# A graph network's edge sort: digit one-hot and values laid out column by column, the one-hot stationary in the placing matmuls

## The diff under test

The one-hot of the middle digit is stored column by column with its 16 digits adjacent, and `val` likewise, as [column, 16 payload rows, 16 digits]. In the product that makes `val`, the innermost axis is now the digit: `pw` is repeated along it, and `oh_j` is read adjacent. Placing makes `oh_t` the stationary operand and multiplies all 256 columns of `val` in one matmul, where two matmuls had halves of `val` stationary and 128 columns of `oh_t` moving. The result is therefore transposed: it goes to `vT` straight from `vv`, and the transpose is used for the destinations instead, in a function of its own. The steps stand 4/3 groups apart instead of 3/2.

```diff
--- before.py
+++ after.py
@@ -277,11 +277,11 @@
         pos_i = table("pos_i", [T], I32)
         dig_i = table("dig_i", [3, T], I32)
         dig = table("dig", [3, T], FP16)
-        oh_j = table("oh_j", [JS, T], FP16)
+        oh_j = table("oh_j", [T, JS], FP16)
         oh_w = table("oh_w", [BLK, T], FP16)
         pw = table("pw", [2, BLK, T], FP16)
         oh_t = table("oh_t", [2, PB, P], FP16)
-        val = table("val", [2, 2 * BLK, JS, PB], FP16)
+        val = table("val", [2, PB, 2 * BLK, JS], FP16)
         low = table("low", [P], FP32)
         vv = table("vv", [P], FP32)
         v_i = table("v_i", [P], I32)
@@ -403,8 +403,8 @@
             return k, tile - tile0[k]
 
 
-        step_at = lambda g, n: [i for i in range(n) if 1 + 3 * i // 2 == g]
-        stage_at = lambda n, j: 1 + 3 * n // 2 + 2 * j
+        step_at = lambda g, n: [i for i in range(n) if 1 + 4 * i // 3 == g]
+        stage_at = lambda n, j: 1 + 4 * n // 3 + 2 * j
         turn_groups = lambda k: max(groups0(k - 1) if k else 0,
                                     stage_at(len(pieces(tiles_of(k), PB)), 4) if k < CHUNKS else 0)
         nodes = lambda u: range(2 * u, min(2 * u + 2, BINS))
@@ -645,7 +645,9 @@
                     c.inc(v.tensor_copy(dig[:, :, 0:m], dig_i[:, :, 0:m]))
                     after(v, c)
                     for a, b in pieces(m, OB):
-                        c.inc(one_hot(oh_j[:, :, a:b], iota_b, dig[:, 1, a:b]))
+                        shape = [P, b - a, JS]
+                        c.inc(v.tensor_tensor(out=oh_j[:, a:b, :], in0=iota_l[:, 0:JS].unsqueeze(1).to_broadcast(shape),
+                                              in1=dig[:, 1, a:b].unsqueeze(2).to_broadcast(shape), op=ALU.is_equal))
                         c.inc(one_hot(oh_w[:, :, a:b], iota_b, dig[:, 2, a:b]))
                     after(v, c)
                     c.inc(v.tensor_tensor(
@@ -661,19 +663,21 @@
                                     in0=iota_l[:, :].unsqueeze(1).to_broadcast([P, b - a, P]),
                                     in1=dig[:, 0, a:b].unsqueeze(2).to_broadcast([P, b - a, P]),
                                     op=ALU.is_equal).then_inc(s_val, 1)
-                    shape = [P, 2 * BLK, JS, b - a]
+                    shape = [P, 2 * BLK, b - a, JS]
                     v.tensor_tensor(
-                        out=val[:, q % 2, :, :, 0:b - a],
-                        in0=pw[:, :, :, a:b].rearrange("p l w t -> p (l w) t").unsqueeze(2).to_broadcast(shape),
-                        in1=oh_j[:, :, a:b].unsqueeze(1).to_broadcast(shape), op=ALU.mult).then_inc(s_val, 1)
+                        out=val[:, q % 2, 0:b - a, :, :].rearrange("p t l j -> p l t j"),
+                        in0=pw[:, :, :, a:b].rearrange("p l w t -> p (l w) t").unsqueeze(3).to_broadcast(shape),
+                        in1=oh_j[:, a:b, :].unsqueeze(1).to_broadcast(shape), op=ALU.mult).then_inc(s_val, 1)
 
                 def slots(k):
                     v.wait_ge(s_low, k + 1)
                     after(v, c)
                     v.scalar_tensor_tensor(out=vv[:, :], in0=bank[4][:, P:2 * P], scalar=1024.0, in1=low[:, :],
                                            op0=ALU.mult, op1=ALU.add).then_inc(s_v, 1)
-                    v.wait_ge(s_v, k + 1)
-                    c.inc(v.tensor_copy(v_i[:, :], vv[:, :]))
+
+                def destinations(k):
+                    v.wait_ge(s_vt, k + 1)
+                    c.inc(v.tensor_copy(v_i[:, :], bank[2][:, 256:256 + P]))
                     after(v, c)
                     v.tensor_scalar(out=dst0[:, k % 2, :], in0=v_i[:, :], scalar1=8191, scalar2=None,
                                     op0=ALU.bitwise_and).then_inc(s_dst, 1)
@@ -865,6 +869,7 @@
                         values(i + 1)
                     pair(NEXT + i)
                 slots(0)
+                destinations(0)
                 incidences(0)
                 runs(0)
                 bins_one_hot(1)
@@ -906,6 +911,8 @@
                                 runs(k)
                         if n and g == stage_at(n, 0):
                             slots(k)
+                        if n and g == stage_at(n, 1):
+                            destinations(k)
                         if n and g == stage_at(n, 2):
                             rows_of_slots(k)
                         if n and g == stage_at(n, 3):
@@ -971,11 +978,9 @@
                     if a == 0 and k:
                         t.wait_ge(s_v, k)
                     for j in range(b - a):
-                        for l in range(2):
-                            ins = t.matmul(bank[4][:, l * P:(l + 1) * P],
-                                           val[:, q % 2, l * BLK:(l + 1) * BLK, :, j].rearrange("p w j -> p (w j)"),
-                                           oh_t[:, q % 2, j, :], start=(a == j == l == 0),
-                                           stop=(b == tiles_of(k) and j == b - a - 1 and l == 1))
+                        ins = t.matmul(bank[4][:, 0:2 * P], oh_t[:, q % 2, j, :],
+                                       val[:, q % 2, j, :, :].rearrange("p w j -> p (w j)"),
+                                       start=(a == j == 0), stop=(b == tiles_of(k) and j == b - a - 1))
                     ins.then_inc(s_plc, 1)
 
                 def turn(k):
@@ -1102,11 +1107,11 @@
                     a.activation(low[:, :], bank[4][:, 0:P], ACT.Copy).then_inc(s_low, 1)
 
                 def keep(k):
-                    a.wait_ge(s_vt, k + 1)
+                    a.wait_ge(s_v, k + 1)
                     if k == 0:
                         a.wait_ge(s_zero, 16 * 5)
                     a.activation(vT[:, k, :].rearrange("p (j w) -> p w j", w=BLK),
-                                 bank[2][:, 256:256 + P].rearrange("p (w j) -> p w j", j=JS), ACT.Copy).then_inc(s_vTs, 1)
+                                 vv[:, :].rearrange("p (w j) -> p w j", j=JS), ACT.Copy).then_inc(s_vTs, 1)
 
                 def hot(k, g):
                     u = group0[k] + g
```

## The program it belongs to

```python
edge_index = jnp.stack([src, dst])
h = jnp.maximum(_layernorm(x, axis=-1), 0.0)
# first layer, row = edge_index[0], col = edge_index[1], and one self edge of weight 2 per node
msg = h[col] * ew[:, None]
sums = segment_sum(msg, row, num_segments=n)
cnt = segment_sum(ones_like(ew), row, num_segments=n)
x = x + relu(concatenate([sums / maximum(cnt, 1), h], axis=1) @ kernel + bias)
# second layer: q, k, v per edge, exp of clipped scores, segment sums by row, residual and layer norm
```

## Baseline

| what | value |
|---|---|
| time, median of 3 runs | 4502.37 us (4500.02 to 4508.73) |
| the profiled execution: span | 4512.4 us |
| PE busy | 2530.1 us (56%) |
| VectorE busy | 3083.7 us (68%) |
| ScalarE busy | 2055.8 us (46%) |
| GpSimd busy | 3313.2 us (73%) |
| VectorE busy from 300 to 1900 us | 1042.73 of 1600 us |
| granted TensorE clock, mean | 0.626 |

### Profiler output for the unedited kernel

One profiled execution on the slowest core, in us unless ns is written; L12 is line 12 of the kernel. 1 busy time (PEld: TensorE's weight loads), 2 busy tenths in 40 slices (PEclk: granted clock), 3 DMA queues, 4 the chain that ended last, 5 costly groups with the idle time before them and its releaser, 6 DMA issues. The chain is left out here.

```text
span 4512.4 us, 77412 instructions
## 1 busy us (share of the span) xinstructions
PE 2530.1 (56%) x19172; PEld 2134.8 (47%) x19172; DVE 3083.7 (68%) x8516; ACT 2055.8 (46%) x5988; POOL 3313.2 (73%) x3364
## 2 busy tenths in 40 slices
PE   5645555545555545544355566665666666666662
PEld 3434444434444444443334555555555555555551
DVE  7766667666667667655376777777777777777777
ACT  4343553543553543654544444444444444444442
POOL 4777777777777777777747777777777777777774
PEclk9666666666666666665566665656555565556565
DMA  3433433433433433443534444444444444444444
GB/s 97 105 85 86 103 91 82 103 94 80 102 97 75 103 96 78 103 101 95 92 116 115 132 132 132 132 132 132 132 132 132 132 132 132 132 132 132 132 131 58
DMA packets 258610, 496.17 MB, mean 110 GB/s; under 512 B 73651, under 2 KB 168363, under 8 KB 258188
## 3 DMA queue, kind: packets, MB, share of 16 engines
q0 software_dynamic: 153968, 371.50, 31.9%
q1 hardware_dynamic: 96700, 116.10, 9.7%
q10 hardware_dynamic: 7520, 3.61, 0.3%
HBM read 471.43 MB, written 59.32 MB: 118 GB/s over the span
## 5 line engine op out<-in xcount | busy, mean ns | idle before, releaser
L550 POOL DMA_INDIRECT got<-hk_table,dst x1563 | 1626.9, 1041 | 507.5 <-issue 466.2
L1502 POOL DMA_INDIRECT kv<-kv_table,dst_i x1611 | 1527.7, 948 | 492.1 <-issue 488.5
L1022 PE MATMUL bank<-got,oh 128*128 x2187 | 593.8, 281 | 960.4 <-issue 401.1
L782 DVE TENSOR_TENSOR acc<-acc,bank 128x129 f32 x2187 | 634.8, 290 | 660.9 <-PE bank L1024 201.5
L1653 PE MATMUL bank<-q,ohT 128*128 x4833 | 558.4, 292 | 774.8 <-DVE prod L1522 729.3
L1653 PEld LDWEIGHTS bank<-q,ohT 128*128 128x128 bf16 x4833 | 440.2, 132 | 917.0 <-issue 525.8
L1663 PE MATMUL bank<-wv_s,oh_f 128*128 128x136 f32 x3222 | 813.3, 418 | 10.5 <-DVE wv_s L1543 10.5
L1022 PEld LDWEIGHTS bank<-got,oh 128*128 128x128 bf16 x2187 | 280.2, 128 | 1078.6 <-issue 914.6
L1663 PEld LDWEIGHTS bank<-wv_s,oh_f 128*128 128x128 f32 x3222 | 706.0, 307 | 11.4 <-DVE wv_s L1543 11.3
L1119 ACT ACTIVATE away<-iota,negx 128x128 bf16<-128x128 f32 x2187 | 707.2, 386 | 0.0
L1125 ACT ACTIVATE oh<-away 128x384 bf16<-128x384 bf16 x733 | 383.1, 523 | 594.4 <-PE bank L1024 554.6
(11 more groups left out here) (216 smaller groups left out, 3244.1 us busy)
## 6 DMA issues: line engine op xcount, KB each, us to landing
lane_r<-lane_of_slot SPq DMA_DIRECT2D x269, 192.0 KB, 3.4
slots_by_bin<-sorted_chunk SPq DMA_DIRECT2D x637, 61.0 KB
kv<-kv_table,dst_i POOLq DMA_INDIRECT x1611
got<-hk_table,dst POOLq DMA_INDIRECT x1563
kv_table<-qkv SPq DMA_DIRECT2D x12, 512.0 KB, 2.9
hk_table<-hk POOLq DMA_DIRECT2D x6, 772.0 KB, 5.8
own_part<-oh ACTq DMA_DIRECT2D x24, 128.0 KB, 1.8
out<-o SPq DMA_DIRECT2D x12, 256.0 KB
```

The lines of the kernel that those rows point to most:

```text
L550: g.indirect_dma_start(out=got[:, (tile0[k] + t) % RING0, :], out_offset=None, in_=hk_d, in_offset=bass.IndirectOffsetOnAxis(dst0[:, k % 2 ...
L782: v.tensor_tensor(out=o, in0=o, in1=total0(u)[:, i * W0:(i + 1) * W0], op=ALU.add)\
L1022: t.matmul(o, w, low, start=True, stop=False)
L1502: g.indirect_dma_start(out=kv[:, r, i, :], out_offset=None, in_=kv_d, in_offset=bass.IndirectOffsetOnAxis(dst_i[:, t:t + 1], 0))\
```

## Forecast, written ahead of the run

GpSimd's gathers were taken to bound the sort at 167 us a block, the consumer nearly level at 160; the consumer at 172 would lose 5 us a block, 60 us over 12 blocks. Likeliest 4550 us, range 4460 to 4630.

## On the chip

The edit cost 4.4% of the run time.

The changed kernel takes 4702.95 us (4695.88 to 4704.92) against 4504.84 us for the kernel before in the same comparison: ratio 1.0439, 95% interval 1.0427 to 1.045. It is slower by 198 us, three times the 60 us of the sum and outside the range.

What follows compares the result with a forecast made beforehand.

Steps and rivals of the forecast that it cites:

- the sum: Per block, the consumer's 160 us becomes 178, less some 6 of covered waits: 172 against 167; 12 blocks, 60 us.
- The rate of the new product and the VectorE time it takes: In VectorE's 21 steps a block, val takes about 1.75 us, 0.8 more each: 17 us a block, plus 1 for one-hot.
- What it gives to GpSimd: Gathers beside the old val stretch to 1.56 us, none beside oh_t; without val's share, 8 us a block, they need 157.
- The closer steps: Steps 1.33 groups apart only pack the heavy part more tightly; no size given.
- The first block: With no gathers beside it, the sort's first block loses up to 7 us.
- waits for TensorE before the additions: VectorE waits 12 us a block for PE before the additions; the longer val covers some 6 us of waits for PE.
- The rival to the other side: VectorE's idle time absorbs longer val; gathers pace 159 us a block, saving 96: 4406 us furthest, likelier 4460; chance faster 0.28.

## Afterwards

### Why the prediction was wrong

The direction was right, and the size was off by a factor of three (60 us forecast, 198 measured).

The main cause is the slower product on VectorE. With the digit innermost, one of its inputs repeats a number along that axis, and 1536 elements took 1.75 us instead of 0.95, in 21 steps a block. With the old layout put back into the changed kernel, the time fell from 4703 to 4576 us, although its matmuls then read strided columns. The slower product costs in two ways, by VectorE's time and by holding gathers, and the forecast had only the first. The second cause is the spacing of the steps: with 3/2 groups put back into the changed kernel it took 4643 us, 60 us less. The two effects overlap in the ring, and their sizes need not add up exactly.

Step by step:

- *The rate of the new product and the VectorE time it takes.* Forecast 1.75 us, measured 1.751. The net loss forecast from this time was 5 us a block, 60 us in all. That term was nearly right: an added reduction of 0.945 us a step in the kernel before, which holds no gather, cost 83 us, in proportion some 70 us for the product's 0.8 us (an estimate). The Trainium skill, "VectorE: DVE Perf Modes", section "Mode 2×_1P — pack two bf16 into one 32-bit read", asks for 16-bit elements at a step of one. By that rule a product with an input that repeats one number would run at one result a cycle, and the trace agrees: 1536 elements in 1.751 us against 0.954.

- *What it gives to GpSimd: the step that failed.* The prediction said that the one-hot `oh_t` stretches no gather, that the slow product would stretch none any more, and that without the old product's share, some 8 us a block, a block's gathers would need 157 us, less than the 172 us of the engines that use them. It went by one gather beside the fast `val`, as though only such a product disturbed them. The trace of the kernel before already held the opposite: of the gathers that began between 400 and 1400 us, 58 of the 70 that met an `oh_t`, which runs at the slow rate, were held (25 us in all, beside 33 us for the fast `val`, which is 5.5 and not 8 us a block). In the changed kernel the slow `val` held 110 of the 111 that began while it ran, for 90 us. Over the run the gathers took 98 us more instead of some 96 us less. From 300 to 1900 us a block took 181 us: 170 us of gathers and the gaps between their issues, where 157 were forecast, and 11 us of waits for the ring on top. So the pace was not that of the slower side alone, as the sum had it; GpSimd's own work and its waits for the others added up. At the old spacing the slow product with its new matmul cost 141 us, 58 more than the added reduction of about the same VectorE time. The held gathers are the measured part of these 58 us; the placing matmuls, which wait for the longer product too, were not separated from them.

- *Which instructions hold a gather.* The products and one-hots have two inputs in SBUF and hold the gathers, whose indices are read from SBUF; the additions have an input in PSUM, the reductions have one input, and they held none of 182 and 66. A gather that came first held nothing: 83 slow products that began while a gather ran took 1.749 us on average, and in the kernel before 70 fast ones took 0.952 us, their plain time. The Trainium skill, "SBUF — State Buffer", section "Who interferes with whom", says that a VectorE instruction with two SBUF inputs contends with a GpSimd instruction that reads SBUF, and that the one that comes second blocks until the first has ended. The traces agree where VectorE came first (110 of 111) and differ where the gather did; there the measurement decides.

- *How much of the holding counts.* Not all. The same 0.95 us a step, spent once in a second one-hot and once in a reduction, took 4625 and 4582 us. Of the 43 us between them 13 arose before the first gather; the other 30 stand against 48 us of longer gathers, and 15 us less were waited for the ring. A part of the 43 us may also be TensorE's, because the placing matmuls waited for the second one-hot and not for the reduction.

- *The closer steps.* The prediction said that they only pack the heavy part more tightly, and gave them no term. They cost 45 us alone in the kernel before (4544 us) and 60 us in the changed kernel. The ring holds 64 gathered tiles; when the placing is packed into 27 groups instead of 31, the sums fall further behind in it, the ring fills, and GpSimd waits: 107 us instead of 37.5 in the kernel before, and 133 against 76 in the changed one. TensorE's waits for the additions, 300 to 1900 us, show the sums falling behind: 282 us in the kernel before, 391 with the closer steps alone, 360 with the slow product alone, 424 with both. TensorE's waits for gathers shrink at the same time, over the run from 124 to 103 us in the kernel before and from 141 to 73 us in the changed one, but the kernels are slower all the same.

- *The first block.* Up to 7 us forecast, 17 measured. There `val` took 1.41 us already in the kernel before, beside GpSimd's own tensor operations on the node table, and took 2.20 us in the changed one: 0.8 us more in each of 21 steps is some 17 us, and nothing covered it. An added reduction of 0.945 us a step put the first gather off by only 5 us, a second one-hot of 0.95 us by 18. The rows read for the prediction showed `val` only in the later blocks.

- *TensorE.* Nothing measured puts the new matmul on the path. One matmul of 256 columns was busy for 0.205 us, as long as the two of 128 that it replaced (0.103 each), and only weight loads were saved. The sum took off 6 us a block for waits for TensorE before the additions that the longer product would cover. These waits were 12 us a block in the kernel before and 9 with the slow product at the old spacing, a fall of 3; with the closer steps as well they were 16. What the new matmul and the moved transpose do alone, with the old layout and spacing, was not run; with the old layout, the strided reading made the matmul slow (0.370 us).

The rival to the other side, in which VectorE's idle time absorbs the longer product and shorter gathers set the pace, fell with the gathers' sign: there were no shorter gathers in the changed kernel, and where there were (the added reduction, 1.024 us on average), the ring's waits of 143 us took it back.

### What to carry to other kernels

Beside GpSimd-issued gathers, count each VectorE instruction twice: for its own time, and for the gathers that begin while it runs, if it reads two operands from SBUF. Whether an instruction holds them is settled by all gathers that begin inside it, never by one that happened to be long; one with an input in PSUM, or with one input only, as the additions and reductions here, held none. Where a ring couples a steady producer with a consumer that has a heavy part, spreading the heavy part over more groups is worth time in itself, and an innermost axis along which an input repeats should be kept out of 16-bit products: here it took 1.75 us instead of 0.95.

### What the hardware did that was not expected

A gather that met a two-input SBUF instruction was not slowed but held: between 400 and 1400 us it ended 0.81 to 0.83 us after the recorded end of that instruction, whether that one ran at the fast rate (`val` before, 53 of 54) or at the slow rate (`val` after, 110 of 111). That is 0.13 us less than a gather's plain 0.95 us, and the gathers that began in the last 0.13 us of a one-hot were not held. The two exceptions began within 0.01 us of their `val`, which took 1.00 and 1.80 us. A gather that came first held nothing: 83 slow products that began while one ran took 1.749 us on average. GpSimd's tensor operations are another matter, since in the first block the same `val` took 2.20 us beside them instead of 1.75. And a matmul with its 256 moving columns 6 elements of 2 bytes apart was busy for 0.370 us, against 0.205 with adjacent ones, at mean granted clocks of 0.59 and 0.62 in the stretch from 300 to 1900 us.
